# Routing of half the tokens in the slots of the causal attention, its sends ahead of the expert stage

## Chip, cores and metric

The kernel runs on one core of a Trainium2 chip. The metric is the device time of one execution in microseconds.

## What is computed

Four layers, each an attention and a feed-forward block, both behind a layer norm and added to the residual. The change touches the first layer alone (shapes cut to what matters, the norms' scale and shift are 1 and 0):

```python
# x: [8 sequences, 256 tokens, 128]; 16 heads of width 8, causal
x = x + layernorm(attention(layernorm(x)))
# layer 0's feed-forward: one shared expert for all tokens, 7 routed ones, two for each token
shared_out = expert(h, sg, su, sd)             # (silu(h @ g.T) * (h @ u.T)) @ d.T, 352 wide
logits = h @ wr.T + rb
scores, idx = top_k(softmax(logits), 2)
scores = scores / scores.sum(-1)
out = shared_out + sum over e of w[..., e] * expert(h, rg[e], ru[e], rd[e])
x = x + layernorm(out)                          # h = layernorm(x)
```

## The kernel before, in words

**Stages.** Each attention and each feed-forward block is a stage with a program of its own for every engine; the order of work in a program is written out by hand, and semaphores tie the engines together. `x` stays in SBUF as 16 tiles of 128 tokens. Engines are named as in the profile: PE (TensorE), DVE (VectorE), ACT (ScalarE), POOL (GpSimd), SP (the queue of loads).

**Attention 0** (`attention8`) goes through 13 slots `s` of 6 steps `u`. In a slot the engines work on several of the 8 sequences at once: projections of sequence s-1, scores for row maxima of s-2 (`L815` reads them on DVE), scores for the exponential of s-3 (`L1017`, ACT), values, pick and output of s-3 and s-4, and norm and residual of s-5 (`L892`, then `L734` on POOL). PE writes scores into a bank, DVE or ACT reads them, and PE waits for that before it writes the next. `busy` (`L1145`) sets filler products of the identity at places listed in `FIRST` and `LAST`; each product shows as two instructions. Meanwhile SP places a ones matrix and fills the DRAM tensor `rows` (`fill_rows`, one part a place), POOL and ACT split expert weights into a high and a low part. In slot 11 `Ahead` makes statistics and the power of the first four tiles (`ahead.stats`, `ahead.variance` on DVE, `ahead.power` on POOL).

**Expert stage 0** (`experts`). The 16 tiles form 4 runs of 4 tiles. The routing of a run is a chain over the engines:

- `stats`: mean and variance of 4 tiles (DVE, `L1853` to `L1861`), the power -0.5 (POOL, `L1763`), `norm` (DVE, `L1866`, writes `yrow`)
- 4 transposes (PE, `L2481`), a copy `yT` (ACT, `L2267`), the `router` product (PE, `L2492`)
- `score`: logits and the top two (DVE, `L1932` to `L1952`), `gap` and `one_hot` (DVE, `L1962` to `L1975`), a Tanh of the gap (ACT, `L2278`)
- `ranks` on PE (`L2378` to `L2387`): the number of earlier rows for the same expert; `spot` (DVE, `L2003` to `L2012`): the row in DRAM; `share` (DVE, `L1990`, `L1991`)
- `send` (POOL, `L1775`): 8 indirect DMAs scatter the run's 512 tokens, twice each, into `rows`. POOL waits for indices, shares and the copies on ACT

Once the sends of runs 0 and 1 are over, a table on DVE (`early`) gives the expert and the place of 10 early blocks, after runs 2 and 3 another (`map`) those of 28 late blocks, and SP loads blocks of 128 rows (`L1739`).

The 54 work items are one block through one expert each: 10 shared blocks (read out of `yrow`), 10 early, 4 shared, 28 late, 2 shared. An item is six products gate and up (`L2411` to `L2413`), Silu on ACT, a product on DVE, transposes, six products down (`L2437`); the transposes of the next item's block (`L2400`) stand between. Items go through "slots" of an event list, in which the routing steps are set:

```python
events = [("stats", 0), ("stats", 1), ("norm", 0), ("stats", 2), ("router", 0), "slot", ("score", 0), ("norm", 1),
          "slot", ("gap", 0), ("one_hot", 0), ("spot", 0), ("share", 0), ("send", 0, 0), ("send", 0, 1),
          ("send", 0, 2), "slot", ("router", 1), ("stats", 3), ("send", 0, 3), ("score", 1), ("norm", 2), "slot",
```

Every engine runs through this one list and does its own part of each event. Results of routed items go out by indirect DMAs on POOL (`L1782`). Filler products (`keep_busy`, `L2316`) stand at norm, router and ranks.

**Start-up.** SP loads `spread`, `masks` and `pick` with one semaphore between them; DVE's cast of `spread` (`L781`) waits for all three.

Of the kernel before, what the change touches and what calls it, by code (L numbers as in the profile page):

```python
# [547 lines left out]
def attention8(nc, g, layer, key, prefetch=None, background=None, spare=None, ffn_key=None, experts_dram=None,  # L548
               load_next=None):
# [15 lines left out]
    with ExitStack() as ctx:  # L565
# [3 lines left out]
        spread = st.sb("spread", [P, 16, P], F32R)  # L569
# [7 lines left out]
        rot = st.sb("rot", [P, 2 * SEQ])  # L577
# [28 lines left out]
        ahead = Ahead(nc, st, g, RT if causal else T)  # L606
# [7 lines left out]
        LASTS = SEQS - 1  # L614
        if ffn_key:
            def each(name, n, shape):
# [7 lines left out]
                turn_banks=1, nav_banks=1, together=((0, 1), (2, 3), (4,), (5,), (6,), (7,)))  # L624
        block = ctx.enter_context(nc.Block())
# [30 lines left out]
        def _(sp):  # L656
# [10 lines left out]
            for i in range(SEQS):  # L667
                for h in range(2):
                    place(i, h)
                    if background:  # L670
                        background(sp, 2 * i + h)
                if load_next and i == 2:
                    sp.wait_ge(spread_ready, 1)
                    load_next(sp)
# [5 lines left out]
        def _(pool):  # L680
# [73 lines left out]

            for s in range(SLOTS):
                for u in range(S):
# [3 lines left out]
                    if causal and s == LASTS + 4 and u == MP:  # L760
                        ahead.power(pool)
# [16 lines left out]
        def _(dve):  # L778
            def operands():
                dve.wait_ge(g.loaded["shared"], 48)  # L780
                nc.vector.tensor_copy(spread[:, :, :], g.spread[:, :, :]).then_inc(spread_ready, 1)  # L781
                dve.wait_ge(loaded, 16)
                if causal:
                    dve.wait_ge(g.loaded["first"], 32)
                    nc.vector.tensor_copy(masks[:, :, :], g.masks[:, 0:1, :])
# [165 lines left out]

            if rope:
# [4 lines left out]
            for s in range(SLOTS):  # L957
                for u in range(S):
# [3 lines left out]
                    if causal and s == LASTS + 4 and u == MP:  # L962
# [3 lines left out]
            if causal:  # L966
                dve.wait_ge(ahead.var_ready, 1)
# [27 lines left out]
        def _(act):  # L995
# [108 lines left out]

            for s in range(SLOTS):
                for u in range(S):
                    step(s, u)
                    if ffn_key:
                        ffn_step(s, u)
            if ffn_key:  # L1110
# [25 lines left out]
        def _(pe):  # L1136
# [108 lines left out]
            def pick(i, h):  # L1245
                pe.wait_ge(raw_ready, 4 * i + 2 * h + 2)
                if h == 0 and i == 0:
                    pe.wait_ge(g.loaded["shared"], 48)
# [22 lines left out]
            def step(s, u):  # L1271
# [2366 lines left out]
```

## Time and profile before

| | us |
|---|---|
| median of 3 runs | 1052.8 (1045.9 to 1055.99) |
| the profiled execution | 1044.85 |
| its span | 1043.1 |
| PE busy | 927.9 |
| DVE busy | 684.9 |
| ACT busy | 518.7 |
| POOL busy | 464.7 |

All rows are from the one profiled execution; its times count from the start of the span. The busy time of an engine is an average over stages with different limits, so the views below are read by stretch. Attention 0 goes to about 178 us, expert stage 0 from there to about 346.

### The profile page before, as it was taken

How to read it: one execution, taken by the hardware profiler on the slowest of the kernel's cores; microseconds unless marked ns; L12 is line 12 of the kernel's file. 1: busy time of each engine (PE TensorE's matmuls, PEld its weight loads, DVE VectorE, ACT ScalarE, POOL GpSimd, SP SyncE). 2: the span in 40 equal slices, each digit the busy share in tenths (PEclk: the TensorE clock that was granted, in tenths of full speed). 3: DMA queues.
4: the chain of work that ended last, by engine and by line, in shares of the span. 5: the costliest groups of instructions: out<-in, count | busy, mean ns of one | idle time of the engine just before them, and what ended most of it. 6: DMA issues, size and time to landing. Idle time of an engine off the chain costs nothing. (4 is left out here: it accounts for less than half of the span.)

```text
span 1043.1 us, 23954 instructions
## 1 busy us (share of the span) xinstructions
PE 927.9 (89%) x8287; PEld 731.2 (70%) x8302; DVE 684.9 (66%) x1911; ACT 518.7 (50%) x1023; POOL 464.7 (45%) x512
## 2 busy tenths in 40 slices
PE   6898988999993899999989999999999977969990
PEld 5666666899993766665776666777666855869990
DVE  4677764664444778888577667676586778764444
ACT  2566663244442377776545545444445434324442
POOL 2355555464345413232363333343456432686443
PEclk9999999999997899999999999999999989999995
DMA  9211110022113024222210012210111720022214
GB/s 303 75 56 56 57 56 22 26 74 68 46 45 90 1 80 138 66 64 70 62 41 2 3 43 43 43 37 7 43 43 43 270 83 0 27 66 76 58 44 121
DMA packets 80751, 66.44 MB, mean 64 GB/s; under 512 B 6706, under 2 KB 73441, under 8 KB 80251
## 3 DMA queue, kind: packets, MB, share of 16 engines
q1 hardware_dynamic: 71899, 54.34, 18.5%
q0 software_dynamic: 4512, 8.47, 2.4%
q10 hardware_dynamic: 4224, 2.10, 0.8%
q8 instruction: 71, 1.16, 0.5%
q14 instruction: 45, 0.37, 0.1%
HBM read 38.76 MB, written 26.58 MB: 63 GB/s over the span
## 5 line engine op out<-in xcount | busy, mean ns | idle before, releaser
L815 DVE TENSOR_REDUCE a_rowmax<-a_banks 128x4 f32<-128x1024 f32 (+1 forms) x112 | 136.8, 1222 | 49.8 <-PE a_banks L1200 19.3
L2710 POOL TENSOR_TENSOR a_both<-a_probs 128x512 f32<-128x512 f32 x64 | 86.9, 1357 | 138.7 <-ACT a_probs L3018 138.6
L1017 ACT ACTIVATE a_probs<-a_banks 128x1024 f32<-128x1024 f32 x112 | 114.9, 1025 | 57.1 <-PE a_banks L1181 42.8
L1782 POOL DMA_INDIRECT acc<-m_result,m_yb x77 | 75.5, 981 | 85.8 <-DVE m_result L2088 47.0
L3018 ACT ACTIVATE a_probs<-a_banks 128x1024 f32<-128x1024 f32 x64 | 65.6, 1025 | 89.4 <-PE a_banks L3189 89.4
L2222 ACT ACTIVATE m_gate<-m_banks 128x352 f32<-128x352 f32 (+1 forms) x93 | 42.9, 461 | 98.7 <-PE m_banks L2413 98.6
L2868 DVE TENSOR_REDUCE a_rowmax<-a_banks 128x4 f32<-128x1024 f32 x64 | 77.8, 1219 | 10.2 <-PE a_banks L3162 10.2
L1775 POOL DMA_INDIRECT rows<-m_yrow,m_idx x64 | 64.9, 1014 | 37.7 <-issue 20.0
L3205 PE MATMUL a_banks<-a_probs,a_V 128*64 128x256 f32 x512 | 69.4, 392 | 0.0
L691 POOL TENSOR_SCALAR_AFFINE_SELECT a_probs<-a_probs 128x512 f32<-128x512 f32 (+1 forms) x48 | 38.1, 794 | 68.7 <-ACT a_probs L1017 68.7
L2073 DVE TENSOR_TENSOR m_h<-m_banks,m_gate 128x342 f32<-128x342 f32 (+1 forms) x55 | 28.5, 517 | 55.3 <-ACT m_gate L2222 45.5
L2437 PE MATMUL m_banks<-e_down,m_hT 128*128 (+2 forms) x462 | 64.3, 275 | 0.0
L2437 PEld LDWEIGHTS m_banks<-e_down,m_hT 128*128 128x128 f32 (+2 forms) x462 | 57.7, 191 | 0.2 <-issue 0.2
L1223 PE MATMUL a_banks<-a_probs,a_V 128*32 128x256 f32 x720 | 57.5, 391 | 0.2
L2411 PE MATMUL m_banks<-e_gu_hi,m_y_hi 128*128 x154 | 56.0, 363 | 0.4 <-issue 0.4
L1145 PE MATMUL a_banks<-ident 128*128 128x128 f32 x332 | 47.6, 291 | 7.6 <-DMA w_att<-in_att 6.2
L1181 PE MATMUL a_banks<-a_QT,a_KT 25*128 25x256 f32 x384 | 48.1, 325 | 6.5 <-DVE a_rowmax L815 4.9
L1145 PEld LDWEIGHTS a_banks<-ident 128*128 128x128 f32 x332 | 42.7, 202 | 10.8 <-DMA w_att<-in_att 6.2
L2413 PE MATMUL m_banks<-e_gu_hi,m_y_lo 128*128 x154 | 49.5, 321 | 0.0
L2316 PE MATMUL m_banks<-ident 128*128 128x128 f32 x348 | 47.6, 295 | 2.0 <-DVE m_score L1932 1.2
L2412 PE MATMUL m_banks<-e_gu_lo,m_y_hi 128*128 x154 | 49.3, 320 | 0.0
L1195 PE MATMUL a_banks<-a_KT,a_QT 24*128 24x256 f32 x384 | 48.1, 328 | 0.9 <-ACT a_KT L1029 0.9
(398 smaller groups left out, 2538.2 us busy)
## 6 DMA issues: line engine op xcount, KB each, us to landing
rows<-fill SPq DMA_DIRECT2D x16, 520.0 KB, 4.4
a_factor<-recip_rows SPq DMA_DIRECT2D x28, 256.0 KB, 4.6
rows<-fill SPq DMA_DIRECT2D x15, 455.0 KB, 4.1
m_yb<-rows SPq DMA_DIRECT2D x77, 65.0 KB, 1.9
a_expert<-in_experts SPq DMA_DIRECT2D x16, 257.5 KB, 3.6
e_gu_lo<-in_gu SPq DMA_DIRECT2D x1, 2736.0 KB
e_last_row<-in_last_rows SPq DMA_DIRECT2D x1, 2736.0 KB
e_gu_lo<-in_gu SPq DMA_DIRECT2D x1, 2464.0 KB, 12.7
```

The costliest lines, as they stand in the source:

```text
L815: nc.vector.reduce_max(o, src, AX).then_inc(rowmax_ready, 1)
L1017: nc.scalar.activation(probs[h][:, k, :, :], ps[:, 4:6, :], ACT.Exp, scale=SCALE).then_inc(exp_done, 1)
L1145: mm(ps[:, bank, 0:P], g.ident[:, :], g.ident[:, :], start=True, stop=True)
L1223: last = mm(o[:, 0:SEQ], v, probs[h][:, b // 2 + (0 if causal else 2 * kt), jj, (b % 2) * SEQ:(b % 2 + 1) * SEQ], start=kt == 0, stop=kt = ...
L1775: nc.gpsimd.indirect_dma_start(rows.rearrange("n p c -> (n p) c"), bass.IndirectOffsetOnAxis(idx[:, c:c + 1], 0), yrow[k][:, r * RT + t, : ...
L1782: nc.gpsimd.indirect_dma_start(acc.rearrange("k n d -> (k n) d"), bass.IndirectOffsetOnAxis(yb[b % YB][:, P:P + 1].bitcast(U32), 0), resul ...
L2411: mm(o, y_hi[i % 3][:, :], gu_hi[:, s], start=True, stop=False)
L2437: last = mm(ps[:, out_bank(i), 0:P], hT[i % 2][0:r, c, :], part[0:r, c, :], start=c == 0, stop=c == FC - 1)
L2710: nc.gpsimd.tensor_tensor(both[u % 4][:, :, :], p[:, :, 0, :], p[:, :, 1, :], ALU.add).then_inc(both_ready, 1)
L2868: nc.vector.reduce_max(rowmax[i % 2][:, :, j, :, n].rearrange("p t h -> p h t"), ps[:, b:b + 2, :].rearrange("p h (t k) -> p h t k", t=T), ...
L3018: nc.scalar.activation(probs[u % 4][:, :, :, :].rearrange("p h t q -> p h (t q)"), ps[:, 4:6, :], ACT.Exp, scale=SCALE).then_inc(exp_done, 1)
L3205: last = mm(ps[h * D64:(h + 1) * D64, 6, 0:SEQ], V[i % 3][:, kt, j, :], probs[b][:, h, kt, :], start=kt == 0, stop=kt == T - 1)
```

## The change

The routing code moves out of `experts` into a class `Routing`, with its buffers and semaphores made before attention 0. Layer 3's expert stage calls the same methods in its old order. For layer 0:

- Runs 0 and 1 are routed inside attention 0's slots, up to their spots and shares. Each engine gets a `route_step`.
- `Ahead` is gone from attention 0, and the fillers of slots 9 to 12 are set anew.
- The expert stage begins with the statistics of runs 2 and 3 and with the 16 sends of runs 0 and 1; runs 2 and 3 are routed behind its slots. 14 shared items come first instead of 10, then 10 early, 28 late and 2 shared. The `keep_busy` fillers of layer 0 at norm, router and ranks are gone.
- SP loads the weights `att1` and `ffn1` at this stage's beginning instead of at the start-up.
- The fill of layer 0's `rows` is issued two parts a place at the first four places.
- `spread` has a semaphore of its own; it is loaded into `yrow` and cast once into a tile that layer 1 uses too. Of `masks` only the plane in use is passed.

```diff
-FIRST_SHARED = 10
+FIRST_SHARED = 14
...
# attention8, VectorE
+            def route_step(s, u):
+                at_step = {(4, 5): ["tables"], (7, 4): ["stats 0"], (8, 3): ["norm 0"], (9, 0): ["stats 1"], (9, 2): ["norm 1"],
+                           (9, 4): ["scores 0"], (9, 5): ["choices 0"], (10, 1): ["share 0"], (10, 2): ["scores 1"],
+                           (10, 3): ["spots 0", "choices 1"], (10, 5): ["share 1", "spots 1"]}
...
-                    if causal and s == LASTS + 4 and u == MP:
-                        dve.wait_ge(x_done, RT // T)
-                        ahead.stats(dve, range(RT))
-                        ahead.variance(dve)
...
# attention8, GpSimd
+                if (s, u) == (2, 3):
+                    route.constants(pool)
+                if (s, u) in ((8, 0), (9, 1)):
+                    route.power(pool, ((8, 0), (9, 1)).index((s, u)))
...
# attention8, ScalarE
+                if (s, u) in ((8, 4), (9, 4)):
+                    route.second_rows(act, ((8, 4), (9, 4)).index((s, u)))
+                if (s, u) in ((9, 2), (10, 0)):
+                    route.turned(act, ((9, 2), (10, 0)).index((s, u)))
+                if (s, u) in ((10, 0), (10, 4)):
+                    route.ratio(act, ((10, 0), (10, 4)).index((s, u)))
...
# attention8, TensorE
                 if u == 0 and i2 in valid:
                     pe.wait_ge(stack_ready, 4 * min(ip, SEQS))
+                    if route and i2 == LASTS:
+                        pe.wait_ge(route.logits_read, 1)
...
-            LAST = {SEQS + 1: {1: 3, 3: 1, 4: 2}, SEQS + 2: {1: 3, 3: 1, 4: 2}} if causal else \
+            LAST = {SEQS + 1: {0: 2, 1: 3, 2: 3},
+                    SEQS + 2: {0: 2, 1: 2, 2: 2, 3: 2, 4: 2},
+                    SEQS + 3: {1: 3, 3: 2}, SEQS + 4: {0: 3, 2: 2}} if causal else \
...
+                if (s, u) == (9, 1):
+                    pe.wait_ge(mrow_ready, 2 * (s - 3) + 2)
+                    route.turn(pe, 0)
+                if (s, u) == (9, 3):
+                    pe.wait_ge(route.yT_ready, 1)
+                    busy(2, 1)
+                    route.router(pe, 0)
+                if (s, u) == (9, 4):
+                    pe.wait_ge(mrow_ready, 2 * (s - 2) + 1)
+                    busy(2, 0)
+                if (s, u) == (9, 5):
+                    pe.wait_ge(mrow_ready, 2 * (s - 2) + 1)
+                    busy(2, 0)
+                    route.turn(pe, 1)
+                if (s, u) == (10, 1):
+                    route.router(pe, 1)
+                if (s, u) == (10, 2):
+                    pe.wait_ge(mrow_ready, 2 * SEQS)
+                    pe.wait_ge(route.logits_read, 1)
+                    route.ranks(pe, 0)
+                if (s, u) == (10, 4):
+                    pe.wait_ge(route.logits_read, 2)
+                    route.ranks(pe, 1)
...
-                busy(17, 4)
+                busy(16, 4)
...
# the event list of expert stage 0
+    behind = {-1: [("norm", 2)], 0: [("early", 0)], 1: [("router", 2)], 2: [("score", 2)], 3: [("gap", 2), ("one_hot", 2)],
+              5: [("spot", 2), ("share", 2), ("send", 2)], 6: [("norm", 3)], 8: [("router", 3)], 9: [("score", 3)],
+              10: [("gap", 3), ("one_hot", 3)], 12: [("spot", 3), ("share", 3), ("send", 3)], 14: [("map", 0)]}
+    events = [("stats", 2), ("stats", 3), ("send", 0), ("send", 1)]
+    for n in range(-2, W + 2):
+        events += [("slot", n)] + behind.get(n, [])
+    return events
...
# a method of Routing (the others hold the code that stood in experts)
+    def send(self, pool, r, some, choices=(0, 1)):
+        pool.wait_ge(self.idx_ready, r + 1)
+        pool.wait_ge(self.share_ready, r + 1)
+        pool.wait_ge(self.copied, r + 1)
+        pool.wait_ge(self.places_ready, 1)
+        pool.wait_ge(self.g.filled[self.layer], 16 * self.g.fill_parts)
...
# experts, SyncE
+            if not by_distance:
+                load_next(sp)
+            sp.wait_ge(route.rows_sent[0], route.sent(late=False))
+            sp.wait_ge(route.early_map, 1)
...
# attention8, SyncE and VectorE
+            return (2 * n, 2 * n + 1) if n < 4 else (n + 4,) if n + 4 < g.fill_parts else ()
...
-                dve.wait_ge(g.loaded["shared"], 48)
-                nc.vector.tensor_copy(spread[:, :, :], g.spread[:, :, :]).then_inc(spread_ready, 1)
+                if causal:
+                    dve.wait_ge(g.loaded["spread"], 16)
+                    nc.vector.tensor_copy(spread[:, :, :], g.raw_spread).then_inc(spread_ready, 1)
```

## Rows read from the trace of the kernel before

**Rows 1.** The page, part 1: busy us (share), instructions of an engine.

```profile
...
PE 927.9 (89%) x8287; PEld 731.2 (70%) x8302; DVE 684.9 (66%) x1911; ACT 518.7 (50%) x1023; POOL 464.7 (45%) x512
...
```

**Rows 2.** Stretches: us, busy time (instructions) by engine, clock, DMA share, GB/s.

```profile
...
138.50:154.14 15.64, 13.83 (x177) 9.44 (x178) 10.23 (x15) 9.04 (x14) 7.05 (x10) 1.00 0.21 63
154.14:167.08 12.94, 12.28 (x149) 8.57 (x148) 2.72 (x10) 8.67 (x13) 8.88 (x11) 1.00 0.14 43
178.00:192.00 14.00, 10.94 (x68) 10.08 (x69) 8.10 (x54) 2.88 (x7) 2.82 (x7) 0.76 0.00 1
182.00:186.00 4.00, 4.00 (x20) 3.87 (x19) 1.00 (x8) 1.39 (x3) 1.01 (x1) 0.50 0.01 2
232.00:323.80 91.80, 91.32 (x686) 86.06 (x684) 42.53 (x127) 43.79 (x125) 41.88 (x43) 1.00 0.17 49
...
```

**Rows 3.** Timeline, TensorE, expert stage 0: start us, us, engine, line, operation.

```profile
...
178.46 0.79 PE L2309 MATMUL m_banks<-ident 128*128 128x128 f32 x5 [1.55 <-PEq L167]
...
192.06 0.41 PE L2411 MATMUL m_banks<-e_last_gu_hi,m_y_hi 128*128 128x352 f32 x1
...
228.44 0.41 PE L2411 MATMUL m_banks<-e_gu_hi,m_y_hi 128*128 x1
...
231.82 0.41 PE L2411 MATMUL m_banks<-e_gu_hi,m_y_hi 128*128 x1
...
319.06 0.41 PE L2411 MATMUL m_banks<-e_last_gu_hi,m_y_hi 128*128 128x352 f32 x1
...
```

**Rows 4.** POOL timeline (sends); block loads and transposes by line, 178 to 245 us.

```profile
...
194.27 1.18 POOL L1775 DMA_INDIRECT rows<-m_yrow,m_idx  x1 [10.13 <-DVE m_yrow L1991]
...
214.51 0.96 POOL L1775 DMA_INDIRECT rows<-m_yrow,m_idx  x1 [0.30 <-issue]
...
L1739 SPq DMA_DIRECT2D m_yb<-rows x15: 337/338/777, 219.8 to 245.0; - x15
...
L2400 PE MATMUL m_banks<-ident,m_yb x10: 270/272/329, 222.7 to 243.5; 128*128 128x128 f32 x10
...
```

**Rows 5.** Timeline of VectorE, the routing of run 0 in the expert stage.

```profile
...
178.73 0.81 DVE L1853 BATCH_NORM_STATS2 m_in_stats<-x 128x6 f32<-128x128 f32 x4
...
180.17 1.11 DVE L1866 TENSOR_SCALAR m_yrow<-x,ahead_mv,ahead_rstd 128x128 f32<-128x128 f32 x4
...
185.94 0.18 DVE L1932 TENSOR_TENSOR m_score<-m_banks,w_moe 128x32 f32<-128x32 f32 x1
...
187.46 0.17 DVE L1952 CAST m_top_atf<-m_top_at 128x8 f32<-128x8 uint32 x1
...
190.92 0.15 DVE L1962 TENSOR_TENSOR m_gap<-m_top 128x4 f32<-128x4 f32 x1
...
192.75 0.22 DVE L2010 TENSOR_REDUCE m_spot_f<-m_spot 128x8 f32<-128x64 f32 x1
```

**Rows 6.** Timeline of VectorE in slots 9 and 10 of attention 0.

```profile
...
141.79 1.23 DVE L815 TENSOR_REDUCE a_rowmax<-a_banks 128x4 f32<-128x1024 f32 x1 [1.02 <-PE a_banks L1200]
...
145.18 1.50 DVE L892 TENSOR_SCALAR a_f<-a_f,a_out_mv,a_out_rstd 128x128 f32<-128x128 f32 x2
...
157.12 0.60 DVE L892 TENSOR_SCALAR a_f<-a_f,a_out_mv,a_out_rstd 128x128 f32<-128x128 f32 x2 [1.33 <-POOL a_out_rstd L710]
...
```

**Rows 7.** Timeline of TensorE: a router, a run's transposes, three filler products.

```profile
...
156.28 0.94 PE L1145 MATMUL a_banks<-ident 128*128 128x128 f32 x6
...
193.22 0.95 PE L2492 MATMUL m_banks<-w_moe,m_yT 128*128 128x8 f32 x8
...
198.72 0.66 PE L2481 MATMUL m_banks<-ident,m_yrow 128*128 128x128 f32 x4 [0.42 <-DVE m_yrow L1866]
...
```

**Rows 8.** Timeline of VectorE at the start-up.

```profile
...
12.62 1.23 DVE L781 CAST a_spread<-spread 128x2048 fp32r<-128x2048 f32 x1 [6.49 <-DMA pick<-in_pick]
...
```

**Rows 9.** Groups of ScalarE by line: table load, Tanh.

```profile
...
L1133 ACT ACT_TABLE_LOAD x1 | 1.3, 1283 | 0.0
...
L2278 ACT ACTIVATE m_th<-m_gap 128x4 f32<-128x4 f32 x4 | 0.8, 206 | 2.1 <-DVE m_gap L1962 2.1
...
```

More of the change, by code:

```diff
@@ L950, in ffn_step, with route_step @@
                         ffn.normed(dve, 7)
+            def route_step(s, u):
+                at_step = {(4, 5): ["tables"], (7, 4): ["stats 0"], (8, 3): ["norm 0"], (9, 0): ["stats 1"], (9, 2): ["norm 1"],
+                           (9, 4): ["scores 0"], (9, 5): ["choices 0"], (10, 1): ["share 0"], (10, 2): ["scores 1"],
+                           (10, 3): ["spots 0", "choices 1"], (10, 5): ["share 1", "spots 1"]}
+                for what in at_step.get((s, u), []):
+                    if what == "tables":
+                        dve.wait_ge(g.loaded["moe0"], 16)
+                        route.regions(dve)
+                        route.tables(dve)
+                        continue
+                    what, r = what.split()
+                    r = int(r)
+                    if what == "stats":
+                        dve.wait_ge(x_done, 2 * r + 2)
+                        route.stats(dve, r)
+                    if what == "norm":
+                        route.norm(dve, r)
+                    if what == "scores":
+                        route.scores(dve, r)
+                    if what == "choices":
+                        route.gaps(dve, r)
+                        route.choices(dve, r)
+                    if what == "share":
+                        route.share(dve, r)
+                    if what == "spots":
+                        route.spots(dve, r)
             if rope:
@@ L1511, in fill_rows @@
                   g.fill[:, :].rearrange("p (o c) -> p o c", o=1).to_broadcast([P, b - a, ROW])).then_inc(done, 16)
[L1514 to L1526 removed]
+EARLY_RUNS = {0: RUNS // 2, 3: RUNS // 2}
@@ L1560, in mixed_events, with experts @@
     return events + [("map", 0)] + [("slot", s) for s in range(W + 2)]
-def experts(nc, g, layer, key, w, mix=None, out=None):
+def experts(nc, g, layer, key, w, mix=None, out=None, route=None, load_next=None):
     width = F_EXP[layer]
@@ L1660, in experts @@
         ahead = Ahead(nc, st, g, T)
-        rows_sent = [st.sem(f"rows_sent{k}") for k in range(2)]
         block_loaded = [st.sem(f"block_loaded{k}") for k in range(YB)]
@@ L2192, in _ @@
                     residual(r)
-                if (kind, r) == ("c_norm", 0) or (not by_distance and n == 7):
-                    tables()
+                if (kind, r) == ("c_norm", 0):
+                    route.tables(dve)
             dve.wait_ge(x_done, RUNS + 1)
@@ L3518, in load_rest @@
                 load_x(sp, k)
[L3519 removed]
+            load_small(sp, ("moe0",))
             load_experts(sp, 0, a["gu0"], a["down0"], w0)
[L3522 to L3526 removed]
+        attention8(nc, g, 0, "att0", prefetch=load_rest, spare=w0, route=route0)
+        g.w |= {k: high.sb(f"w_{k}", a[k].shape) for k in ("att1", "ffn1")}
+        experts(nc, g, 0, "moe0", w0, route=route0, load_next=lambda sp: load_small(sp, ("att1", "ffn1")))
         first.close()
```

774 lines of the change are left out of this document (421 added, 353 removed).

## The prediction

> **What bounds the kernel now.** The page's busy times come first: TensorE (PE) is busy for 89% of the span, and its chain is the longest of any engine's [rows 1]. That is an average over eight stages, so the next view is busy time by stretch [rows 2]. The expert stage of layer 0 begins at 178.46 and its last work item (one block of 128 rows through one expert) begins at 319.06 [rows 3]. From 232 on TensorE is busy 91.3 of 91.8 us: pure throughput. The first 14 us of the stage look different: 10.9 busy, at a mean granted clock of 0.76, of which 182 to 186 stood at 0.50 (the lower level, 1.2 GHz). Much of what it did there was filler products on the identity. The starts of the items say the same: item 0 at 192.06, 13.6 us into the stage, item 11 at 228.44, 12 at 231.82 [rows 3]. From there the 41 items to the last take 87.24 us, 2.128 each. So the stage runs 140.6 us from its beginning to its last item, where 54 items at 2.128 would be 114.9. The missing 26 us lie ahead of item 12.
>
> What held these items back is the routing chain: statistics, norm, transposes, router, top two, ranks, spots, sends, one run (512 tokens) after the other. The sends follow each other on POOL at 0.96 us each with 0.30 of issue, the first at 194.3 after POOL had sat 10.1 us on VectorE's shares, the eighth of run 1 at 214.51; the early blocks were fetched from 219.8 on and the first was transposed at 222.7 [rows 4].
>
> In the attention ahead of it, the last slots alternate: TensorE writes scores, VectorE takes a 1.22 us row maximum and idles a microsecond before the next [rows 6]. VectorE is busy 10.2 of 15.6 us in slot 9 and 2.7 of 12.9 in slot 10 [rows 2]. That idle time is where the change puts the routing of runs 0 and 1.
>
> **The change, part 1: the expert stage gets shorter.** I lay its new order out from its beginning S, with durations of before. VectorE has the statistics of runs 2 and 3 first: from the first instruction of a run's to the next operation's start it is 1.44 us [rows 5], with some 0.1 more until others see it, so to S+3.3. POOL's two powers (about 1.0 each, estimated from the 1.3 us that one send and its issue take on the same engine) end at S+4.4, then all 16 sends of runs 0 and 1 go out back to back: 16 times 1.265 is 20.2, so the last starts at S+23.4. Before, 219.77 - 214.51 = 5.3 us passed from that start to the first fetch, and 2.9 more to the transpose [rows 4]. So early blocks can be used from S+31.6.
>
> TensorE: the norm of run 2 (1.11 [rows 5]) is done at S+5.6, its transposes (0.66 at full clock [rows 7], twice that at half) follow, and item 0 begins at S+6.5. TensorE has little ahead of this, so I take half clock until about S+10, as before (a mean of 0.76 over 14 us is some 7 us at 0.50 [rows 2]), and item 3 begins at S+14.9: 8.4 us for three items instead of 6.4, one of them waiting about 1 us for the table of early blocks on VectorE. Then come 11 shared items to item 14 (the first of the early blocks) and 39 more, 50 at 2.128: 106.4. Into them fall, on TensorE's path, ranks of run 2 (0.6), the turn of run 3 (0.45) with a stall of 1.45 behind VectorE's norm, a router (0.95, [rows 7]; I take 0.85), ranks of run 3 (0.6) and the late table (231.82 - 228.44 - 2.13 = 1.25 [rows 3]; I take 1.3): 5.2. The last item begins at S+14.9+106.4+5.2 = S+126.5, against S+140.6 before: **14.1 us less**. Item 14 is wanted by its transposes at S+36.5, 5 us after its rows are there; late blocks (sends of run 3 from S+38.7, done by S+48.8, rows usable at S+57) at S+59.6. Both sends are off the path, by margins of 5 and 2.5 us.
>
> **Part 2: the attention gets longer.** For two runs VectorE receives statistics (2 x 1.5), norms (2 x 1.11), scores (185.94 to 187.63, 2 x 1.7), choices and spots (with TensorE's ranks between them from 190.92 to 193.0, so about 1.7 without those, twice) and shares (0.25 each, an estimate from two of the smallest operations): 12.5 us [rows 5]; the 1.4 us of statistics that are made ahead now leave slot 11. TensorE receives two turns (0.66), routers (0.95) and ranks (about 0.5): 4.2 us [rows 7]. Its fillers change from 6 pairs of identity products in each of the slots 9 and 10 to 14 and 10, at up to 0.31 a pair (0.94 for three [rows 7]); most of them stand where it would wait. ScalarE receives copies of 0.6 and two Tanh.
>
> None of that is free where it stands between TensorE's scores and a row maximum. Slot 9 has only 1.0 us of VectorE's idle time ahead of a maximum, so statistics of run 1 cost 0.5, norm 1 about 0.3, scores 0 about 0.7, and TensorE's turn, router and filler 1.6: +3.1. Slot 10 has VectorE free, but its engines now wait for each other on a chain (Tanh, scores 1, spots 0, choices 1, ranks 1) with TensorE at its end: +0.6 in its first two steps, +1.0 in the third, +0.2 in the fourth, +1.4 where ranks 1 wait for the choices: +3.2. Slots 11 and 12 stay within 0.3. Slots 4 to 8 take tables, statistics 0 and norm 0: +0.8. I take **+7.1 us**.
>
> The bounds: VectorE's work vanishes in its idle time, and of TensorE's 4.2 us half takes the place of fillers and waits, +2; or the part of VectorE's 12.5 us that lies in slots 9 and 10 (10 of it) shows in full, +10.
>
> Norms run while POOL computes. In slot 9 the same pair of normalising operations took 1.50 us, in slot 10 0.60 [rows 6]; POOL was at work in the first case. The Trainium skill ("SBUF — State Buffer", section "Who interferes with whom") says that VectorE in its two-port modes and GpSimd exclude each other for a whole instruction, whichever issued first. By the trace's 0.60 the norms would cost 2.4 us in all, by its 1.50 they would cost 6.0; the ends above hold both.
>
> **Part 3: the start.** VectorE's first cast waits until 12.62 for a load that it doesn't need (pick), 1.23 us long [rows 8]. With a semaphore of its own it runs earlier. Its gain is at most 1.23 and not below 0, as TensorE has nothing new to wait for; I take **-1.0**. The fill of the rows is issued two parts a place at first; SP has nothing urgent behind it: 0, at most +0.5. The later layers keep their order: 0.
>
> **The sum.** -14.1 + 7.1 - 1.0 = -8.0 us, of an execution of 1044.85 (span 1043.1). The median before, 1052.8, is 8 us above that execution, so on the median's footing the forecast is 1052.8 - 8.0 = **1044.8**. About 1% (10.5 us) is what a measurement of this kernel can tell from no change.
>
> **Rivals.**
> A. The tail's idle time takes the routing almost whole: +2 instead of +7.1, 1052.8 - 13.1 = 1040. For it: VectorE busy 2.7 of 12.9 us in slot 10. Against: in slot 9 each wait of TensorE already ends on VectorE's row maximum.
>
> B. The routing is a serial chain in slots 9 and 10. Each of its steps waits for the one before on another engine, and the attention's own steps, queued behind on the same engines, wait with it. The place is TensorE's router and ranks of slots 9 and 10; the price is everything in full: VectorE 12.5, TensorE 4.2, ScalarE 2.8, and if Tanh needs a table beside the exponential's, four loads of 1.28 [rows 9], 5.1: 25 less 3 for the removed work, +22, so 1052.8 - 14.1 + 22 - 1 = 1060, slower. It decides once slots 9 and 10 together pass 28.6 + 15.1 = 44 us. If TensorE's clock falls in these waits as it did from 181 on, 12 us of busy time in slot 10 double: 1072. Against: Tanh took 0.206 us in the expert stage with no load beside it, and steps of different runs overlap. The Trainium skill ("ScalarE: Activation LUTs", section "Table sets: the hidden batching unit") lists tanh in the exponential's set, by which no load would come; no row here has Tanh between exponentials.
>
> C. It doesn't do what it says: the early blocks are still late. The sends begin later than S+4.4, or the weights of the next layer, which SP now loads at the stage's beginning, hold up the rows. From 5 us on every us of lateness at item 14 is lost. Were the first send as late as before (15.8 us into the stage), item 14 would stall for 15.8 - 4.4 - 5 = 6.4: 1051.
>
> D. TensorE's clock stays at half beyond S+10: ten more us there cost five: 1050. This is part of the forecast's own range.
>
> **Chances.** Forecast (1041 to 1050) 0.48, A 0.27, C 0.13, B 0.12. Faster than 1042.3 (by over 1%): most of A and a fifth of the forecast, 0.34. Slower than 1063.3: half of B and some of C, 0.09. The rest, 0.57, is within 1%. The range from 1035 to 1056 holds the forecast, A with its bound, C, and leaves out B and what the runs' own spread (1045.9 to 1056 before) may add.
>
> **What would show it.** Right: the first item about 6.5 us into the expert stage, item 14 without a wait, and 126.5 us from the stage's beginning to its last item; slots 9 and 10 3 us longer each. Wrong: TensorE waiting for block loads at item 14 (C), a table load beside L2278's Tanh or waits of TensorE on choices and spots of 2 us and more in slot 10 (B), slots 9 and 10 as long as before (A).

## The result and the profile after

The changed kernel took 1044.77 us (median of 20 runs, 1039.58 to 1058.76); the kernel before, timed beside it, 1050.62 (20 runs). The ratio is 0.9953, 95% interval 0.9934 to 0.9972: 0.47% or 4.9 us faster, and so within 1%. Ratios, and the median clocks and the line through the runs below, leave out the slow runs, those more than 1.5% above the fastest of their kernel; the medians in us hold all runs. The forecast was -8.0 us and 1044.8. The profiled execution took 1044.56 us (span 1042.8), against 1044.85 (1043.1) before. These two are not a typical pair: the one before is among the fastest of its kernel, with a mean clock of 0.969 against 0.962, as the last part of this section explains. They are compared stretch by stretch, not as wholes.

The page, busy times and the line of granted clocks (beside [rows 1]):

```profile
...
PE 929.9 (89%) x8240; PEld 730.2 (70%) x8240; DVE 685.3 (66%) x1910; ACT 518.3 (50%) x1023; POOL 462.1 (44%) x512
...
PEclk9999998999997999999999999999999988989996
...
```

TensorE's busy time went up by 2 us; work at half clock counts for more in it (eight products of `L1271` take 0.66 us at 156.92, at half clock, and 0.40 at 162.15, at full). The line of clocks (40 slices of 26 us) has an 8 in the slice from 156 to 182 us, the attention's last slots, where before had a 9.

**The expert stage** did what it should. Timeline of TensorE, the first product of the stage and its first item (197.28), with four starts of the attention ahead, and below it the first early block's transposes and the last item [rows 3]:

```profile
...
154.50 0.33 PE L1228 MATMUL a_banks<-a_QT,a_KT 25*128 25x128 f32 x2 [0.74 <-DVE a_rowmax L832]
...
160.36 0.79 PE L1231 MATMUL a_banks<-a_QT,a_KT 25*128 25x256 f32 x4
...
173.41 0.19 PE L1960 MATMUL a_banks<-m_one_hot,m_upper 128*128 128x64 bf16 x1 [1.55 <-DVE m_chosen L1818]
...
178.69 0.72 PE L1288 MATMUL a_banks<-a_probs,a_V 128*32 128x128 f32 x16
...
190.97 1.13 PE L2527 MATMUL m_banks<-ident 128*128 128x128 f32 x8 [1.03 <-PEq L167]
...
197.28 0.64 PE L2610 MATMUL m_banks<-e_last_gu_hi,m_y_hi 128*128 128x352 f32 x1
...
```

```profile
...
228.22 0.27 PE L2599 MATMUL m_banks<-ident,m_yb 128*128 128x128 f32 x1
...
```

```profile
...
316.90 0.41 PE L2610 MATMUL m_banks<-e_last_gu_hi,m_y_hi 128*128 128x352 f32 x1
...
```

The stage begins at 190.97, item 0 6.3 us later (forecast 6.5), the early block is transposed at 37.3 us without a wait (36.5), the last item begins at 125.9 us (126.5). Before, it was 140.6 [rows 3], so 14.7 us are gained (14.1). Sends on POOL and the line of the block loads, start us and us for the first two [rows 4]:

```profile
...
195.43 1.24 POOL L1712 DMA_INDIRECT rows<-m_yrow,m_idx  x1 [0.19 <-issue]
...
214.65 1.01 POOL L1712 DMA_INDIRECT rows<-m_yrow,m_idx  x1 [0.30 <-issue]
...
```

```profile
...
L2159 SPq DMA_DIRECT2D m_yb<-rows x15: 337/338/984, 218.3 to 250.0; - x15
...
```

The sends run without a gap from 4.5 us into the stage (4.4). The first load follows the start of the last early send by 3.6 us instead of 5.3; why is open.

**The attention** paid 12.5 us for that, not the 6.1 of the forecast (7.1 and -1.0): its end moved from 178.46 to 190.97. Measured between starts on both traces, the first row maximum came 0.5 us earlier (20.68 instead of 21.20), slots 1 to 8 took 1.3 us more, slot 9 5.5 (from its first row maximum at 140.31 to the product at 160.36 above; before 139.55 to 154.14), slot 10 5.4 (160.36 to 178.69; 12.94 before [rows 2]) and the rest 0.9. Busy time by stretch shows what slots 9 and 10 have in them (instructions in brackets, granted clock third from the end):

```profile
...
154.00:156.00 2.00, 1.50 (x14) 0.94 (x14) 1.68 (x16) 0.61 (x2) 1.43 (x2) 0.75 0.00 0
156.00:158.00 2.00, 2.00 (x20) 1.10 (x19) 1.09 (x1) 1.39 (x2) 0.73 (x1) 0.50 0.00 0
158.00:160.00 2.00, 2.00 (x11) 2.00 (x11) 1.06 (x5) 0.02 (x1) 0.36 (x1) 0.50 0.00 0
160.00:162.00 2.00, 2.00 (x17) 0.88 (x19) 0.97 (x8) 0.80 (x1) 0.00 (x0) 0.54 0.00 0
162.00:174.00 12.00, 10.45 (x132) 8.22 (x124) 4.76 (x29) 7.11 (x14) 6.67 (x9) 1.00 0.01 3
174.00:176.00 2.00, 2.00 (x32) 1.51 (x34) 0.00 (x0) 0.98 (x2) 0.13 (x1) 0.87 0.00 0
176.00:178.00 2.00, 2.00 (x18) 0.90 (x11) 0.00 (x0) 0.33 (x2) 1.09 (x1) 0.50 0.03 8
178.00:180.00 2.00, 2.00 (x26) 1.56 (x25) 1.02 (x5) 0.45 (x1) 0.00 (x0) 0.77 0.00 0
...
```

TensorE fell to half clock at 155.0, soon after the wait of 0.74 us that ends at 154.50, until 161.8; and again at 175.5, two microseconds after the wait of 1.55 us that ends at 173.41, until 178.9. Some 10 us of the two slots, and 3.4 more at 22 to 25 us, ran at half speed. Before, the same slots stood at 1.00 [rows 2], with waits of up to 0.74 us in slot 9: a wait of that length alone doesn't bring the fall.

VectorE in slot 9, and ScalarE's Tanh and next table load [rows 5, 6, 9]:

```profile
...
142.95 1.22 DVE L832 TENSOR_REDUCE a_rowmax<-a_banks 128x4 f32<-128x1024 f32 x1
...
147.75 1.75 DVE L1757 TENSOR_SCALAR m_yrow<-x,m_in_mv,m_in_rstd 128x128 f32<-128x128 f32 x4
...
155.87 1.22 DVE L832 TENSOR_REDUCE a_rowmax<-a_banks 128x4 f32<-128x1024 f32 x1
...
```

```profile
...
162.86 0.19 ACT L1936 ACTIVATE m_th<-m_gap 128x4 f32<-128x4 f32 x1
...
172.69 0.21 ACT L1936 ACTIVATE m_th<-m_gap 128x4 f32<-128x4 f32 x1
...
184.50 1.28 ACT L1183 ACT_TABLE_LOAD   x1
```

The norm of run 1 took 1.75 us for four tiles, against 1.11 in the expert stage [rows 5]. POOL split weights beside it (128x352, 147.72 to 148.64); that this is the cause wasn't tried, and before, POOL's power (180.35 to 181.39) ran beside a norm of 1.11 us as well. The statistics of run 1 push the second row maximum to 142.95, 2.64 us behind the first (2.24 before); the slot's last, behind the norm and scores 0, stands at 155.87. Tanh between the exponentials took 0.19 and 0.21 us; the next table load stands behind the attention's work. By the Trainium skill ("ScalarE: Activation LUTs", section "Table sets: the hidden batching unit") tanh and exp share a set, and the trace agrees.

**All executions.** From the last item to the end the changed trace is 1.9 us longer than the one before (725.9 against 724.0), which with the 14.7 gained and the 12.5 paid brings the two spans within 0.3 us. There too the clock differs: from 858 to 884 us, far behind the stages that were changed, it stood at 0.87 against 1.00.

Each run lists its mean granted clock, over the whole execution. The median was 0.9635 before (82 runs on three chips) and 0.960 changed (30 runs, those above and those of `again`); on the chip of `again` alone 0.963 (30 runs) and 0.959 (11). Where both kernels have runs at one clock, the changed one is faster by more than the medians say: at 0.958 to 0.961 a mean of 1051.3 (17 runs) against 1044.4 (17), at 0.962 to 0.965 1048.8 (23) against 1042.0 (4): 6.8 to 6.9 us. A line through the runs of all kernels of this study, one slope and an offset for each kernel, gives 0.62 us for 0.001 of clock, give or take 0.06. By the same line the kernels stand at 1049.0 before and 1042.5 changed at a clock of 0.963, 6.5 us apart. The 0.0035 of clock lost are 2.2 us by it, and 6.5 less 2.2 is 4.3, near the 4.9 that were measured here and the 4.5 of `again`.

### The profile page after: what moved, and what is told of

The parts are those of the page before. It is cut to its first block and busy times, and to the rows that moved or that the text cites. A ratio compares the mean times of both kernels' runs of the same rounds, so it can differ in the third digit from the quotient of the medians.

```text
span 1042.8 us, 23846 instructions
## 1 busy us (share of the span) xinstructions
PE 929.9 (89%) x8240; PEld 730.2 (70%) x8240; DVE 685.3 (66%) x1910; ACT 518.3 (50%) x1023; POOL 462.1 (44%) x512
## 5 line engine op out<-in xcount | busy, mean ns | idle before, releaser
L1195 PE MATMUL a_banks<-ident 128*128 128x128 f32 x374 | 54.3, 292 | 7.7 <-DMA w_att<-in_att 6.1
L1195 PEld LDWEIGHTS a_banks<-ident 128*128 128x128 f32 x374 | 48.3, 202 | 11.1 <-DMA w_att<-in_att 6.1
L2301 DVE SCALAR_TENSOR_TENSOR m_h<-m_banks,m_yb,m_gate 128x352 f32<-128x352 f32 x38 | 22.2, 583 | 40.9 <-ACT m_gate L2451 40.9
```

Of the source, the lines that this page charges most:

```text
L1195: mm(ps[:, bank, 0:P], g.ident[:, :], g.ident[:, :], start=True, stop=True)
```

## The experiments

Theory 1: the routing in the slots costs about what was forecast at full clock; what it cost beyond that is TensorE's clock, which falls in the last slots. Theory 2, the rival: the tail is a serial chain, each routing step waiting for another engine. Ratios are to the kernel before, timed on the same chip. The runs from `again` to `serial` share a chip, those from `both` to `no_fill` another, the last four a third. The clock is the median of all runs; the two columns before it are read from the one profiled execution. Between kernels whose intervals overlap widely (`again` and `early_choices`, `both` and `both_m0`, `lean` and `best_again`) the medians decide nothing, and the traces are read instead.

| run | us, median | ratio (95%) | expert stage begins | from slot 9's first row maximum | median clock |
|---|---|---|---|---|---|
| before, profiled | | | 178.46 | 38.91 | 0.9635 |
| changed, profiled | 1044.77 | 0.9953 (0.9934 to 0.9972) | 190.97 | 50.66 | 0.960 |
| again | 1046.15 | 0.9957 (0.9931 to 0.9982) | | | 0.959 |
| fill | 1041.42 | 0.992 (0.9891 to 0.9949) | 185.05 | 46.17 | 0.965 |
| early_choices | 1043.05 | 0.9966 (0.9933 to 1.0) | 183.57 | 44.44 | 0.959 |
| serial | 1055.29 | 1.0071 (1.0037 to 1.0106) | 197.88 | 59.06 | 0.9545 |
| both | 1040.88 | 0.9937 (0.9904 to 0.9969) | 183.64 | 44.45 | 0.963 |
| both_m0 | 1039.56 | 0.9919 (0.9887 to 0.9952) | 183.43 | 44.45 | 0.966 |
| first10 | 1055.44 | 1.0029 (0.9988 to 1.007) | | | 0.954 |
| no_fill | 1051.6 | 1.0019 (0.9987 to 1.0052) | 195.37 | 56.37 | 0.9465 |
| best_again | 1037.99 | 0.9875 (0.9839 to 0.991) | 183.98 | 44.45 | 0.966 |
| scores_late | 1038.83 | 0.9889 (0.9848 to 0.993) | 183.80 | 44.97 | 0.968 |
| start_wait | 1039.53 | 0.9914 (0.9886 to 0.9942) | 183.50 | 44.44 | 0.966 |
| lean | 1040.8 | 0.9913 (0.9883 to 0.9943) | 188.04 | 47.99 | 0.964 |

### again: the changed kernel once more

> The changed kernel as it is, as the base for the others. Theory 1 (clock): of the 12.5 us by which the attention's end moved back, some 4 us are TensorE's work at half clock in two stretches (154.9 to 161 and 175.3 to 178.5 us), each behind a wait of its own (0.74 and 1.55 us), and 1.3 us more stand at 22 to 25 us; so its executions should differ by the mean granted clock, about 1 us for each 0.001 of it. Theory 2 (serial chain): the tail is long because each routing step waits for one on another engine; then the profiled tail is the same 12 to 13 us whatever the clock did. By both about 1045 us.

0.9957 beside the first 0.9953, and its runs spread with the clock: 1041.1 us at 0.967, 1042.6 at 0.968, 1047.7 at 0.951. The price is 0.62 us for 0.001 by the line, not 1. The first half of theory 1's expectation, that the clock always falls in the same two stretches, isn't kept: in this run's trace, its longest execution (1059.91 us at 0.941), TensorE stood at 0.50 from 164 to 178 us, and at 1.00 at 155 to 161. Where the clock falls differs from execution to execution.

### fill: fillers in the waits

```diff
-            FIRST = {1: {2: 17}, 2: {0: 2, 2: 2, 5: 4}, ...
+            FIRST = {1: {2: 17, 5: 4}, 2: {0: 2, 2: 2, 5: 4}, ...
...
                 if (s, u) == (9, 4):
                     pe.wait_ge(mrow_ready, 2 * (s - 2) + 1)
-                    busy(2, 0)
+                    busy(5, 0)
...
                 if (s, u) == (10, 4):
+                    busy(6, 2)
                     pe.wait_ge(route.logits_read, 2)
```

> Filler products set into three waits of TensorE: four at the start (slot 1, step 5), three more in slot 9 step 4, six ahead of ranks 1 in slot 10 step 4. Theory 1: the granted clock stays at 1.00 through 154 to 162, 175 to 179 and 22 to 25 us, and the first instruction of the expert stage comes 4 to 5 us earlier, near 186 us: about 1040 us. Theory 2: the fillers stand where TensorE waits anyway; the stage starts at 190 to 192 us as now, 1045 us.

Stretches of the run with fillers, as above, and TensorE's products at the starts of slot 10 (156.52), of the ranks of run 1, of what follows slot 10 (172.83) and of the expert stage:

```profile
...
154.00:162.00 8.00, 8.00 (x98) 5.88 (x98) 5.72 (x35) 5.76 (x10) 3.06 (x5) 1.00 0.01 3
162.00:175.00 13.00, 12.78 (x163) 10.35 (x160) 4.59 (x24) 6.03 (x11) 6.45 (x8) 1.00 0.01 2
175.00:179.00 4.00, 3.53 (x32) 3.29 (x31) 2.27 (x7) 0.80 (x2) 2.73 (x4) 1.00 0.00 0
...
```

```profile
...
156.52 0.50 PE L1231 MATMUL a_banks<-a_QT,a_KT 25*128 25x256 f32 x4
...
168.98 0.19 PE L1961 MATMUL a_banks<-m_one_hot,m_upper 128*128 128x64 bf16 x1 [0.22 <-DVE m_chosen L1819]
...
172.83 0.64 PE L1288 MATMUL a_banks<-a_probs,a_V 128*32 128x128 f32 x16
...
185.05 1.13 PE L2528 MATMUL m_banks<-ident 128*128 128x128 f32 x8 [1.03 <-PEq L167]
```

The clock stays at 1.00 throughout and the stage begins 5.9 us earlier, as theory 1 had it, though the fillers do nothing useful: VectorE's choices still come at the same step. One trace could be luck, since `early_choices` below held its clock without these fillers. The runs show the gain: on one chip `fill` is 3.7 us faster than `again` (95% interval 1.0 to 6.4), and the median clock went from 0.959 to 0.965. At one clock no difference is left (both 1042.5 us at 0.963 by the common line, give or take 1.4 and 0.8).

This trace gives the routing's price at full clock, term by term: first row maximum at 20.08, so -1.1; slots 1 to 8 (to the row maximum at 138.88) +0.5; slot 9 17.64 against 14.59, +3.05; slot 10 16.31 against 12.94, +3.4; the rest 12.22 against 11.38, +0.8. Together +6.6, against the forecast's +6.1. The three more products in slot 9 took nothing: the slot has 17.62 us without them in `early_choices`.

### early_choices: VectorE's order in slot 10

```diff
-                           (9, 4): ["scores 0"], (9, 5): ["choices 0"], (10, 1): ["share 0"], (10, 2): ["scores 1"],
-                           (10, 3): ["spots 0", "choices 1"], (10, 5): ["share 1", "spots 1"]}
+                           (9, 4): ["scores 0"], (9, 5): ["choices 0"], (10, 1): ["share 0"],
+                           (10, 2): ["scores 1", "choices 1", "spots 0"], (10, 5): ["share 1", "spots 1"]}
```

> VectorE makes choices 1 and then spots 0 right behind scores 1 in slot 10 step 2, ahead of the reciprocal and the product with it, instead of behind them in step 3. By both theories the 1.55 us wait of TensorE ahead of ranks 1 goes. Theory 2: -1.5 us in the tail. Theory 1: the half clock of 175.3 to 178.5 behind that wait goes too, 1.4 us more: -3 us, about 1042.

TensorE, a wait in slot 9, starts of slot 10, of the ranks of run 1, of what follows slot 10, of the expert stage:

```profile
...
153.31 0.33 PE L1228 MATMUL a_banks<-a_QT,a_KT 25*128 25x128 f32 x2 [0.74 <-DVE a_rowmax L832]
...
156.75 0.50 PE L1231 MATMUL a_banks<-a_QT,a_KT 25*128 25x256 f32 x4
...
167.50 0.19 PE L1960 MATMUL a_banks<-m_one_hot,m_upper 128*128 128x64 bf16 x1
...
171.36 0.64 PE L1288 MATMUL a_banks<-a_probs,a_V 128*32 128x128 f32 x16
...
183.57 1.13 PE L2527 MATMUL m_banks<-ident 128*128 128x128 f32 x8 [1.03 <-PEq L167]
...
```

The ranks stand right behind the transposes of slot 10, with no wait. Slot 10 takes 14.61 us instead of 16.31 in the run with fillers: 1.7 us, about what the wait was (1.55). In this execution the clock held too (1.00 from 153 to 162 us), although slot 9's wait of 0.74 us is still there. In the runs its median was 0.959, as in the changed kernel, so theory 1's extra 1.4 us did not come in general. Nor do the runs resolve the 1.5 us of the wait: 0.9966 beside the 0.9957 of again, and at one clock 1.0 us under the changed kernel, give or take 1.5. The wait was the place where a fall showed, not what each fall needed.

### serial: all routing behind the attention

The routing steps leave the slots and stand behind the last one, for VectorE in this order (the tables stay); the other engines follow.

```diff
+                at_step = {(4, 5): ["tables"], "end": ["stats 0", "stats 1", "norm 0", "norm 1", "scores 0", "scores 1",
+                                                       "choices 0", "choices 1", "share 0", "spots 0", "share 1", "spots 1"]}
```

> All routing steps of runs 0 and 1 (but the tables) behind the attention's last slot on every engine, two runs interleaved, nothing of the attention beside them. If the slots hide a good part of the routing (forecast's case): the slots get back to about before's length, 11 us less, and a chain of about 16 us plus hand-overs stands at the end: 5 to 9 us slower than the changed kernel, 1050 to 1054. If nothing is hidden in the slots (theory 2 in full): within 2 us of the changed kernel.

TensorE from its last fillers of the slots to the expert stage:

```profile
...
174.66 1.28 PE L1199 MATMUL a_banks<-ident 128*128 128x128 f32 x10
181.90 2.37 PE L1933 MATMUL a_banks<-ident,m_yrow 128*128 128x128 f32 x8 [5.97 <-DVE m_yrow L1747]
...
190.33 0.21 PE L1950 MATMUL a_banks<-m_one_hot,m_upper 128*128 128x64 bf16 x1 [2.85 <-DVE m_chosen L1808]
...
191.48 5.36 PE L1199 MATMUL a_banks<-ident 128*128 128x128 f32 x32
197.88 1.13 PE L2517 MATMUL m_banks<-ident 128*128 128x128 f32 x8 [1.03 <-PEq L167]
...
```

The chain takes 15.6 us from the end of the slots' fillers (174.66 + 1.28) to the next ones (191.48), with 6.0 us of waiting for the norms and 2.85 for the choices. Its ratio of 1.0071 beside the 0.9957 of again, on the same chip, makes it 1.1% slower than the changed kernel; at one clock it is 8.1 us, give or take 1.6. So the slots hide about half of the chain, roughly: in this trace TensorE stood at 0.50 from 182 to 194 us, and at full clock the chain would be shorter. Theory 2 in full, which had this within 2 us, falls.

### both and both_m0: the two together, and fillers in the expert stage

`both` has the edits of fill (without the six ahead of the ranks) and of early_choices. `both_m0` adds:

```diff
                     if by_distance:
                         keep_busy((0, 0, 7, 12)[r], 7)
+                    elif r == 2:
+                        keep_busy(7, 7)
...
+                    if r == -1 and not by_distance:
+                        keep_busy(9, 7)
```

> Fillers at the start and in slot 9 step 4, and choices 1 with spots 0 moved up to slot 10 step 2. Theory 1 (clock): the clock stays at 1.00 through the attention's tail as in the run with fillers, and the wait of 1.5 us ahead of ranks 1 is gone as in the run with early choices: expert stage from 183.6 us on, mean clock 0.965, some 1.5 us under the run with fillers: 1040. Theory 2: as early choices alone, since fillers take no step off the chain: 1042 to 1043, mean clock 0.960.

> As the run before, and 9 and 7 filler products in TensorE's two waits at the expert stage's beginning (behind the first transposes and ahead of run 2's). Theory 1: the half clock of 196 to 199 us goes, item 3 begins 1.5 us earlier relative to the stage; 1038.5. Theory 2: the first items wait for VectorE and ScalarE, not for the clock; the stage from its beginning to its last item stays at 125.2 to 125.9 us.

`both` came as theory 1 said: stage from 183.64, clock 0.963 (0.965 expected), 1040.9. `both_m0`, stretches from the stage's beginning, and TensorE's first product and first item:

```profile
...
183.00:189.00 6.00, 5.24 (x43) 4.89 (x44) 4.26 (x25) 0.56 (x2) 3.14 (x3) 1.00 0.58 200
189.00:193.00 4.00, 3.72 (x28) 3.41 (x28) 1.72 (x8) 2.81 (x7) 3.01 (x4) 1.00 0.16 53
...
```

```profile
...
183.43 1.13 PE L2527 MATMUL m_banks<-ident 128*128 128x128 f32 x8 [1.03 <-PEq L167]
...
189.32 0.41 PE L2610 MATMUL m_banks<-e_last_gu_hi,m_y_hi 128*128 128x352 f32 x1
...
```

The clock stays at 1.00 where the changed kernel had half (196 to 199 there), item 0 comes at 5.9 us instead of 6.3, and the last item at 124.8 us instead of 125.9. All traces agree in this: the last item begins at 123.9 to 124.8 us in the five with these fillers and at 125.2 to 126.2 in the seven without (`first10` aside). The means are 1.4 us apart, as expected of theory 1. The medians of `both` and `both_m0` alone don't resolve it.

### first10: how far the sends are from the path

```diff
-FIRST_SHARED = 14
+FIRST_SHARED = 10
...
-        by_turns = first_early
+        by_turns = first_early if by_distance else 14
```

> The changed kernel with 10 shared items ahead of the early blocks instead of 14 (the switch of the result banks stays at item 14). If the sends are off the path by the margins of the trace: the first load is issued 27.3 us into the stage and usable at 30.2, item 10 wants it at 28.3: 2 us of stall; late blocks are usable at 56.4 us, item 20 wants them at 51.8: 4.6 us more; the last item begins 132.4 us into the stage instead of 125.9, 1051 in all. If the sends still bound the stage with 14 (rival C), 10 would cost 4 items, 8.5 us, in full: 134.5 us. If they bind nowhere, 125.9.

TensorE at the first early block (its profiled execution had a low clock, 0.944, so its lengths are not compared, only this wait):

```profile
...
221.38 0.30 PE L2599 MATMUL m_banks<-ident,m_yb 128*128 128x128 f32 x1 [1.76 <-DMA m_yb<-rows]
...
```

With 10 items ahead the first early block is waited for, 1.8 us (2.0 expected). The late blocks are not: I had overlooked that four shared items stand between the early and the late blocks, which then come no sooner than with 14. So the margin at item 14 is four items less 1.8 us, some 6.7 us; rival C is out. The last item begins at 129.4 us, 3.4 later than in the changed kernel, and at one clock the runs are 3.9 us slower, give or take 1.6. The wait explains 1.8 of that; the rest is open.

### no_fill: the attention's tail without fillers

```diff
-            LAST = {SEQS + 1: {0: 2, 1: 3, 2: 3},
-                    SEQS + 2: {0: 2, 1: 2, 2: 2, 3: 2, 4: 2},
-                    SEQS + 3: {1: 3, 3: 2}, SEQS + 4: {0: 3, 2: 2}} if causal else \
+            LAST = {} if causal else \
...
                 if (s, u) == (9, 3):
                     pe.wait_ge(route.yT_ready, 1)
-                    busy(2, 1)
                     route.router(pe, 0)
```

The two `busy(2, 0)` in steps 4 and 5 of slot 9 are out as well: 28 products of the list (not 24, as the expectation says) and 6 others.

> The changed kernel without the filler products of slots 9 to 12 (the 24 products of the list and the 6 beside the routing steps; 6 and 16 at the very end stay). Theory 1: TensorE idles more, the clock falls in the tail in most executions: mean clock 0.955 or less, 1048 to 1052, though the tail's own work is shorter. Theory 2: the fillers stand on the serial chain, about 0.6 us in each of six steps; without them 3 to 4 us faster, 1041.

```profile
...
140.00:154.00 14.00, 12.32 (x99) 8.46 (x95) 8.38 (x20) 5.68 (x10) 6.31 (x8) 0.60 0.00 1
154.00:162.00 8.00, 7.02 (x52) 4.75 (x52) 4.14 (x18) 3.42 (x6) 2.44 (x3) 0.50 0.01 3
162.00:175.00 13.00, 12.54 (x107) 9.08 (x107) 4.20 (x29) 6.13 (x10) 5.45 (x8) 0.63 0.01 3
175.00:179.00 4.00, 2.74 (x23) 1.99 (x24) 2.28 (x11) 1.77 (x4) 1.49 (x2) 0.50 0.00 0
...
```

The clock stood at half for most of slots 9 and 10; the runs have a median of 0.9465 and 1051.6 us, as theory 1 said. By the line this kernel is 1.3 us under the changed one at one clock, give or take 1.7, and it has no run above 0.953, so what the fillers take on the path can't be read from these runs (lean, below, shows it). All in all the kernel is slower without them (1.0019 against 0.9953).

### best_again, scores_late, start_wait, lean

> The changed kernel with the fillers in its waits, the choices and spots of slot 10 moved up, and the fillers at the expert stage's beginning, once more on another chip, as the base for the next three. 1039 to 1040, mean clock 0.966, expert stage from 183.4 us on, some 0.8 to 1.0% under the kernel before.

This is the kernel of both_m0 once more, the base of the next three. 0.9875, the lowest ratio of the study: with both_m0's 0.9919 it is 0.8 to 1.25% under the kernel before.

scores_late:

```diff
-                           (9, 4): ["scores 0"], (9, 5): ["choices 0"], (10, 1): ["share 0"],
+                           (9, 5): ["scores 0", "choices 0"], (10, 1): ["share 0"],
```

> As the base, but VectorE makes scores 0 behind the sixth row maximum of slot 9 instead of ahead of it. By the forecast's step (scores 0 ahead of a row maximum cost 0.7 us) the expert stage begins 0.7 us earlier, 182.7. If the sixth row maximum has slack, since TensorE has 3.4 us of other work behind its scores before it needs it, nothing changes: 183.4 within 0.3.

```profile
...
183.80 1.13 PE L2527 MATMUL m_banks<-ident 128*128 128x128 f32 x8 [1.03 <-PEq L167]
...
```

183.80, 44.97 us behind slot 9's first row maximum instead of 44.45: nothing won, half a microsecond lost. VectorE's scores 0 cost nothing where they were.

start_wait:

```diff
                     dve.wait_ge(g.loaded["spread"], 16)
+                    dve.wait_ge(g.loaded["shared"], 32)
```

> As the base, but VectorE's cast of spread waits for masks and pick again, as in the kernel before. By the forecast's step the first row maximum comes 1.0 us later (21.2 instead of 20.2) and everything after it; if other work sets the start, 0.

VectorE's cast and the first row maximum, and below them TensorE's first product with `spread` in the kernel before:

```profile
...
10.87 1.23 DVE L798 CAST spread<-m_yrow 128x2048 fp32r<-128x2048 f32 x1 [4.61 <-DMA pick<-in_pick]
...
20.27 1.23 DVE L833 TENSOR_REDUCE a_rowmax<-a_banks 128x8 f32<-128x1024 f32 x1 [4.42 <-PE a_banks L1243]
...
```

```profile
...
16.85 0.36 PE L1337 MATMUL a_banks<-a_hi,a_spread 128*128 128x256 f32 x1 [0.70 <-DVE a_lo L820]
...
```

The cast waits for pick again, as before [rows 8], but pick is there at 10.87 us, and the first row maximum comes at 20.27, as without the wait (20.08 to 20.69 in nine traces; again 20.82, first10 21.02, lean 21.30). The wait costs nothing where pick is there so early. This doesn't rule out the forecast's step. Before, the cast began at 12.62, VectorE had no gap from there to `a_lo`, and TensorE waited 0.70 us for `a_lo`; here, with the cast at 10.87, it doesn't wait. What brought pick 1.75 us earlier wasn't tried; the loads of `att1` and `ffn1`, which no longer stand at the start-up, are one candidate.

lean:

```diff
-            LAST = {SEQS + 1: {0: 2, 1: 3, 2: 3},
-                    SEQS + 2: {0: 2, 1: 2, 2: 2, 3: 2, 4: 2},
-                    SEQS + 3: {1: 3, 3: 2}, SEQS + 4: {0: 3, 2: 2}} if causal else \
+            LAST = {SEQS + 1: {0: 1, 1: 3, 2: 2},
+                    SEQS + 2: {0: 1, 1: 1, 2: 1, 3: 1, 4: 1},
+                    SEQS + 3: {1: 3}, SEQS + 4: {0: 3}} if causal else \
```

The fillers in steps 3 and 5 of slot 9 are one instead of two as well.

> As the base with 13 filler products fewer in the tail (15 instead of 28 in slots 9 to 12 outside the waits, at 0.23 us each). If all of them stand on TensorE's path and the clock holds, the expert stage begins 3 us earlier, 180.4, and 1036.5 in all. Theory 1 sets the other end: where the clock falls behind the longer waits, it is lost again, mean clock 0.955 to 0.960, 1040 to 1044.

TensorE's start of slot 10, and the stretches behind it:

```profile
...
157.00 0.50 PE L1231 MATMUL a_banks<-a_QT,a_KT 25*128 25x256 f32 x4
...
```

```profile
...
162.00:175.00 13.00, 13.00 (x111) 9.77 (x107) 3.96 (x17) 4.91 (x9) 5.99 (x7) 0.51 0.01 2
175.00:179.00 4.00, 3.96 (x45) 2.86 (x37) 2.13 (x12) 1.27 (x2) 0.79 (x2) 0.88 0.00 0
...
```

Slot 9, at full clock, takes 16.95 us (140.05 to 157.00), against 17.62 to 17.63 in the four traces of the base and its like: four fillers fewer are 0.68 us, so these do stand on the path, at 0.17 us each. In slot 10 the clock fell, at about 162, and the stage began at 188.04, 4 us later than with all fillers. The fastest run (1034.74) is the fastest of any kernel, ahead of best_again's 1034.92, while the median (1040.8) is 2.8 us above best_again's; the two ratios' intervals overlap, so whether the 13 products are worth having on average isn't shown (17 of the list's 28 stay, not 15). Just ahead of this fall TensorE shows no wait.

## Why the prediction was right, and where it was not

**The time** of 1044.77 us beside the forecast 1044.8 is luck: the base of three runs (1052.8) was 2.2 us above the 1050.62 of twenty, and the gain was 4.9 us instead of 8.0. The main terms did come out. The stage: -14.7 for -14.1, with item 0, the sends, item 14 and the last item each within a microsecond of its place. The attention at full clock, in the run with fillers: +6.6 for +6.1. One reading was off without effect: four transposes at half clock take 1.09 us (changed kernel, 196.54), not twice 0.66.

**What was missing** is TensorE's clock in the tail. The forecast had it at the expert stage's beginning, where it came as before (half from 196 to 199), and only in rival B for slots 9 and 10, as a consequence of long waits. In the profiled execution it cost 5.9 us there and at the start (12.5 less 6.6); over all runs 2.2 us by the line through them. That and the smaller gain at one clock (6.5 us instead of 8.0) give 4.3, near the 4.9 measured. fill raises the clock, keeps every other step, and has the difference back; no_fill lowers it and is 6.8 us slower (1051.6 against 1044.77; 1.0019 against 0.9953).

**The split of slot 9 was wrong.** I had put 1.5 of its 3.1 us on VectorE's statistics, norm and scores. scores_late shows the 0.7 for scores 0 to be nothing; statistics and norm were not moved by a run. TensorE's own work fills the slot: at full clock, in early_choices, it is busy 16.39 of 17.62 us, against 12.81 of 14.59 before. That is 3.6 us more (eight pairs of fillers, a router, and two turns where the forecast had one), less half a microsecond of waits that they fill. The two norms took 1.59 and 1.75 us, 3.3 in all, between the 2.4 and 6.0 of the forecast. The total came out right because two errors met. Slot 10's +3.2 was measured as 3.4, of which the wait for the choices is about 1.6 (forecast 1.4). What follows slot 10 took 0.8 more, where the forecast had within 0.3.

**The start** was 0.4 to 1.1 us earlier in ten traces of kernels without the wait, about as forecast. Whether by the step that I gave for it isn't settled: the trace of before has 0.70 us of TensorE waiting behind the late cast, and start_wait, with the wait for pick back, had pick too early to show it. first10 had 21.02 us, and lean's trace 21.30, later than before; its first load landed 0.7 us later than the changed kernel's.

**The rivals.** A (the tail takes the routing almost whole) is out: the earliest expert stage of any trace, both_m0's, begins 5.0 us later than before. B: slots 9 and 10 took 38.4 us together, under its mark of 44; engines wait for each other less than it had, as serial shows with 15.6 us of chain of which the slots hide about half, and no table load came; its remark on the clock was the right one. C is out by first10. D: half clock at the stage's beginning lasted 3.4 us, to 8.4 us into the stage, worth about 1.4 by the traces with and without fillers there.

What stays open: what makes the clock fall in one execution and not in the next. In the changed kernel's profile it fell behind waits, in early_choices it held behind the same wait of 0.74 us, in lean's it fell with no wait just ahead. The later loads of `att1` and `ffn1` and the fill of `rows` two parts a place were not run by themselves.

## What to carry to other kernels

Work moved into the idle time of a stage also changes what TensorE does there, and its clock belongs in the sum as a term with a price of its own: read the mean clock of every run, and compare two kernels at one clock before a mechanism is judged by medians. Filler products have two prices, what they take on the path and what the clock gives back; take some away, and read the first from a stretch at full clock (0.17 us each in lean's slot 9) and the second from the runs. Before a step's cost is put down to the engine that receives it, look for the engine whose products fill the slot.

## What the runs showed of the hardware

Filler products in TensorE's waits made the kernel 0.37% faster (fill: 0.992 instead of the 0.9957 of again) without taking a step off the path. At the expert stage's beginning the clock fell to half in the second of two waits of TensorE (2.19 and 1.81 us, changed kernel, at 196.0), and with fillers in them it stayed at 1.00 (both_m0). The mean granted clock of one program differs from execution to execution by up to 0.017 (0.951 to 0.968 in 11 runs of again), and 0.001 of it went with 0.62 us.
